# Column offsets loaded in fours into two register sets, and count-matrix evictions spread over four tiles

### What is the reference?

```python
def rgcn_layer(x, W, self_w, b):
    xW = jnp.einsum('ni,rio->rno', x, W)
    msg = xW[edge_type, src]
    agg = jax.ops.segment_sum(msg, dst, num_segments=2500)
    return agg + x @ self_w + b

h = jax.nn.relu(rgcn_layer(x, W1, self_w1, b1))
y = x + rgcn_layer(h, W2, self_w2, b2)
out = (y - mean(y)) / sqrt(var(y) + 1e-5)
```

### What does the change do?

Sixteen registers held the offsets of sixteen tiles, and one load filled all of them between a one-hot and the add that used the first. Now there are two sets of four. A load of four stands behind the add of every fourth tile and fills the set that is used next. The eviction of a count matrix, four chunks one after the other in one tile, becomes one chunk in each of four tiles, beginning one tile earlier; the lengths that place the dense work follow (22 to 24, the gap from 3 to 4). Four words behind the list of offsets are cleared, as the last load reads past its end.

```diff
-    LOAD = 16
+    LOAD = 4
-    LENGTHS = [22, 86, 43, 37, 35, 20]
-    GAP = 3
+    LENGTHS = [24, 86, 43, 37, 35, 20]
+    GAP = 4
-    evac_at = [[n for n in range(len(GROUPS)) if build_slot[ends[n] - 1] + 2 == slot] for slot in range(MIXED[0])]
+    evac_at = [[(n, i) for n in range(len(GROUPS)) for i in range(CHUNKS) if build_slot[ends[n] - 1] + 1 + i == slot]
+               for slot in range(MIXED[0])]
...
+            dve.memset(offset_row[:, TILES:TILES + LOAD], 0).then_inc(s_ends, 1)
...
-            def evacuate(n):
+            def evacuate(n, i):
                 q, g = n // 2, n % 2
-                if g == 0 and q >= 2:
+                if g == 0 and q >= 2 and i == 0:
                     dve.wait_ge(densed, q - 1)
                     dve.wait_ge(pair_out[q % 2], 16 * (q // 2))
-                for i in range(CHUNKS):
-                    dve.wait_ge(shifted, CHUNKS * n + i + 1)
-                    dve.scalar_tensor_tensor(out=pairs[q % 2][:, i * KC:(i + 1) * KC, g, :],
...
+                dve.wait_ge(shifted, CHUNKS * n + i + 1)
+                dve.scalar_tensor_tensor(out=pairs[q % 2][:, i * KC:(i + 1) * KC, g, :],
...
-            offs = [dve.alloc_register(f"offset{j}") for j in range(LOAD)]
+            offs = [dve.alloc_register(f"offset{j}") for j in range(2 * LOAD)]
+
+            def load_offsets(half, t):
+                regs = offs[half % 2 * LOAD:(half % 2 + 1) * LOAD]
+                dve.reg_load(regs, offset_row[0:1, bass.ds(t, LOAD)])
...
+                load_offsets(0, HOT)
...
-                    if j % LOAD == 0:
-                        some = min(LOAD, MIXED[layer] - j)
-                        dve.reg_load(offs[:some], offset_row[0:1, HOT + j:HOT + j + some])
                     dve.wait_ge(multiplied, M0 + T0 + j + 1)
                     dve.wait_ge(added, A0 + T0 + j)
                     if hot_adds:
                         dve.wait_ge(hot_added, hot_adds)
-                    add(product(0, j), dve.snap(offs[j % LOAD], min_val=0, max_val=LIM)).then_inc(added, 1)
+                    add(product(0, j), dve.snap(offs[j % (2 * LOAD)], min_val=0, max_val=LIM)).then_inc(added, 1)
+                    if j % LOAD == 0:
+                        load_offsets(j // LOAD + 1, HOT + j + LOAD)
                     if layer == 0:
-                        for n in evac_at[j]:
-                            evacuate(n)
+                        for n, i in evac_at[j]:
+                            evacuate(n, i)
...
-                        if j % LOAD == 0:
-                            dve.reg_load(offs[:LOAD], offset_row[0:1, bass.ds(c * BODY + (HOT + MIXED[layer] + j), LOAD)])
-                        dve.wait_ge(multiplied, BODY * c + (M0 + T0 + MIXED[layer] + j + 1))
-
-                        dve.wait_ge(added, BODY * c + (A0 + T0 + MIXED[layer] + j))
-                        add(product(1, j), dve.snap(offs[j % LOAD], min_val=0, max_val=N * R)).then_inc(added, 1)
+                        dve.wait_ge(multiplied, BODY * c + (M0 + T0 + MIXED[layer] + j + 1))
+
+                        dve.wait_ge(added, BODY * c + (A0 + T0 + MIXED[layer] + j))
+                        add(product(1, j), dve.snap(offs[j % (2 * LOAD)], min_val=0, max_val=N * R)).then_inc(added, 1)
                         if j % LOAD == 0:
+                            load_offsets(j // LOAD + 1, c * BODY + (HOT + MIXED[layer] + j + LOAD))
```

More of the change, by code:

```diff
@@ L821, in _ @@
             dve.wait_ge(s_tables, LT)
-            dve.wait_ge(s_ends, 2)
+            dve.wait_ge(s_ends, 3)
             stage(src_col, src_now, 0, 0).then_inc(staged, 1)
@@ L898, in spot_tile @@
                                   ALU.is_equal).then_inc(spotted, 1)
-            def evacuate(n):
+            def evacuate(n, i):
                 q, g = n // 2, n % 2
-                if g == 0 and q >= 2:
+                if g == 0 and q >= 2 and i == 0:
                     dve.wait_ge(densed, q - 1)
                     dve.wait_ge(pair_out[q % 2], 16 * (q // 2))
-                for i in range(CHUNKS):
-                    dve.wait_ge(shifted, CHUNKS * n + i + 1)
-                    dve.scalar_tensor_tensor(out=pairs[q % 2][:, i * KC:(i + 1) * KC, g, :],
-                                             in0=turned[i][:, 0:CC].rearrange("p (k c) -> p k c", k=KC), scalar=0.5,
-                                             in1=later[:, i * CC:(i + 1) * CC].rearrange("p (k c) -> p k c", k=KC),
-                                             op0=ALU.mult, op1=ALU.subtract).then_inc(evacuated, 1)
+                dve.wait_ge(shifted, CHUNKS * n + i + 1)
+                dve.scalar_tensor_tensor(out=pairs[q % 2][:, i * KC:(i + 1) * KC, g, :],
+                                         in0=turned[i][:, 0:CC].rearrange("p (k c) -> p k c", k=KC), scalar=0.5,
+                                         in1=later[:, i * CC:(i + 1) * CC].rearrange("p (k c) -> p k c", k=KC),
+                                         op0=ALU.mult, op1=ALU.subtract).then_inc(evacuated, 1)
             at = dve.alloc_register("at")
             hot_at = dve.alloc_register("hot_at")
-            offs = [dve.alloc_register(f"offset{j}") for j in range(LOAD)]
+            offs = [dve.alloc_register(f"offset{j}") for j in range(2 * LOAD)]
+            def load_offsets(half, t):
+                regs = offs[half % 2 * LOAD:(half % 2 + 1) * LOAD]
+                dve.reg_load(regs, offset_row[0:1, bass.ds(t, LOAD)])
             def add_hot(layer, q, adds):
```

### Where does the old version spend its time?

The page is one execution under the profiler, slowest core; times in us unless marked ns, Lnnn a source line. Parts: engine busy times, 40 slices in busy tenths (PEclk is TensorE's granted clock), DMA queues, the critical chain, the costliest instruction groups (busy, mean ns, idle before and its releaser), DMA issues.

```text
span 1390.8 us, 26010 instructions
## 1 busy us (share of the span) xinstructions
PE 1188.1 (85%) x6968; PEld 1034.6 (74%) x6969; DVE 662.5 (48%) x2436; ACT 501.1 (36%) x434; POOL 968.5 (70%) x1030
## 2 busy tenths in 40 slices
PE   2889888889799898989895888888999878889998
PEld 2667666768787787878784888877877777777786
DVE  5655646546444443444433445454435544454342
ACT  5889867655324443222211000032331112121314
POOL 5667766657677676767736777777777777777775
PEclk9899999999869999999995999977999988997999
DMA  7633343443433333334329455333433433343334
GB/s 267 216 92 103 102 145 90 142 137 103 147 111 115 112 116 109 115 109 116 111 59 347 139 188 169 106 106 116 121 113 109 117 112 115 113 117 115 119 112 127
DMA packets 74181, 180.07 MB, mean 129 GB/s; under 512 B 17455, under 2 KB 39565, under 8 KB 72836
## 3 DMA queue, kind: packets, MB, share of 16 engines
q0 software_dynamic: 48384, 132.19, 32.3%
q1 hardware_dynamic: 25732, 47.07, 9.9%
HBM read 160.75 MB, written 14.95 MB: 126 GB/s over the span
## 4 chain that ended last, share of the span: by engine, by line
PE 56%; issue 9%; DVEq 4%; ACT 3%; DVE 3%; DMA 1%; ACTq 1%; POOLq 0%
PE bank L526 24%; PE bank L515 19%; PE bank L554 6%; ACT packed L644 3%; DVEq L1017 3%; PE bank L488 2%; DVE sums L882 2%; PE bank L492 2%; DMA rows<-hidden,src_now 1%; PE bank L619 1%; DVE onehot L878 1%; PE bank L495 1%; PE bank L539 1%; ACTq L639 0%; PE bank L482 0%
## 5 line engine op out<-in xcount | busy, mean ns | idle before, releaser
L526 PE MATMUL bank<-onehot,rows 128*128 128x96 f32 x4032 | 629.0, 299 | 135.4 <-DVE sums L882 69.3
L526 PEld LDWEIGHTS bank<-onehot,rows 128*128 128x128 f32 x4032 | 604.1, 213 | 189.0 <-issue 90.3
L882 DVE TENSOR_TENSOR sums<-sums,bank 128x192 f32 x1028 | 362.9, 353 | 699.8 <-PE bank L526 493.6
L397 POOL DMA_INDIRECT rows<-in_x_dram,src_now x504 | 477.8, 948 | 226.3 <-PE bank L526 107.6
L397 POOL DMA_INDIRECT rows<-hidden,src_now x504 | 477.8, 948 | 180.9 <-issue 104.2
L515 PE MATMUL bank<-weights,packed 128*125 128x256 f32 x1216 | 308.9, 393 | 28.3 <-ACT packed L644 28.3
L878 DVE TENSOR_SCALAR onehot<-bank,key_now 128x96 f32<-128x96 f32 x1012 | 313.7, 311 | 4.5 <-issue 3.0
L515 PEld LDWEIGHTS bank<-weights,packed 128*125 128x125 f32 x1216 | 219.5, 193 | 59.0 <-ACT packed L644 32.9
L703 ACT ACTIVATE sums<-sums,hot_step 128x1921 bf16<-128x1921 int16 x121 | 221.6, 1897 | 46.6 <-PE bank L539 37.5
L554 PE MATMUL bank<-sums 128*128 128x192 f32 (+1 forms) x800 | 193.1, 351 | 12.9 <-DVE sums L882 12.9
L644 ACT ACTIVATE packed<-sums 128x1000 f32 (+1 forms) x76 | 149.0, 2008 | 128.6 <-DVE sums L882 92.1
(11 more groups left out here) (76 smaller groups left out, 253.0 us busy)
## 6 DMA issues: line engine op xcount, KB each, us to landing
pair_dram<-sums SPq DMA_DIRECT2D x5, 1920.0 KB, 7.2
sums<-pair_dram SPq DMA_DIRECT2D x5, 1920.0 KB, 8.6
rows<-in_x_dram,src_now POOLq DMA_INDIRECT x504
rows<-hidden,src_now POOLq DMA_INDIRECT x504
weights<-in_L_gnn_W_dram SPq DMA_DIRECT2D x16, 256.0 KB
sums<-sums SPq DMA_DIRECT2D x4, 850.0 KB, 7.2
own<-in_x_dram SPq DMA_DIRECT2D x20, 125.0 KB
hidden<-result SPq DMA_DIRECT2D x20, 125.0 KB
```

Of the source, the lines that this page charges most:

```text
L397: return pool.indirect_dma_start(out=rows[:, buf, :], out_offset=None, in_=table, in_offset=bass.IndirectOffsetOnAxis(ap=index, axis=0))
L526: mm = pe.matmul(to[:, h, :], rows[:, buf, h * P:(h + 1) * P], onehot[:, oh, :], start=True, stop=True)
L882: return dve.tensor_tensor(part, part, to, ALU.add)
```

### What were the times without the change?

| what | us |
|---|---|
| median of 3 runs (lowest to highest) | 1388.57 (1388.55 to 1391.7) |
| the profiled execution | 1392.83, its span 1390.8 |
| TensorE matmul busy | 1188.1 (85%) |
| GpSimd busy | 968.5 (70%) |
| VectorE busy | 662.5 (48%) |
| ScalarE busy | 501.1 (36%) |
| mean granted TensorE clock | 0.911 |

### What happened to the run time?

New time over old: 0.9712, so faster.

The changed kernel takes 1350.29 us (median of 4 runs, 1348.8 to 1352.23) against 1390.13 us of the kernel before in the same comparison: a ratio of 0.9712, with a 95% interval of 0.9689 to 0.9736, or 39.8 us less. The profiled execution has a span of 1346.8 us. TensorE's matmuls are busy for 1171.7 us, VectorE for 677.8 us, and the mean granted clock is 0.917.

A forecast was written before the change was run, and what follows sets the result against it. GpSimd's gathering, about 1.25 us a tile, was taken to bound the gain, with TensorE allowing about as much in layer 0. The sum: 1388.6 - 40 (layer 0) - 8 (layer 1) = 1341 us, range 1322 to 1366.

The forecast's parts named there:

- The price of a load: VectorE's hole at each load of offsets: about 0.22 us a register, so about 0.7 us for four offsets.
- The rival: VectorE's loads have a large fixed part: four cost as eight, 398 us against 196.8, time about 1439 us; slower: 0.04.
- The count: VectorE's loads of offsets: 252 where there were 63, at 0.7 us each 176 us, hardly less in sum.
- Where the loads stand: A 0.7 us hole behind an add, next two one-hots made and offsets loaded, is mostly shorter than TensorE's remaining work.
- How much TensorE would stand still: TensorE's waits for adds (69.3 us) and one-hots (47.4 us): four fifths of the 116.7 us would go.
- Layer 0: GpSimd's missed gathers would allow about 50 us over this layer, TensorE's idle time about as much; 40 us taken.
- the second limit: TensorE in layer 0, idle for 15, 15 and 10 us in three windows, allows about as much as GpSimd.
- Layer 1: GpSimd already gathers without a stop here; the layer can give back some 8 us, mostly at its end.

### Why was the prediction right, and which steps missed?

The forecast was 1341 us, between 1322 and 1366, and the measured time was 1350.3 us: the direction and the range held, and the sum behind it was wrong in both layers. That the time lies within 10 us of the forecast is partly luck: in the profiled executions layer 0 gave 13 us more than forecast and layer 1 17 us less, and the two errors nearly cancel.

**Main cause.** Loading sixteen offsets at once held VectorE up for about 3.35 us, longer than TensorE had one-hots and product banks in hand; TensorE stopped, its rows came free late and GpSimd, which sets the pace, gathered late. In the kernel before, when the add behind such a hole was through (it began at 909.11 us), TensorE had stood still for 2.02 us:

```profile
909.61 0.66 PE L526 MATMUL bank<-onehot,rows 128*128 128x96 f32 x4 [2.02 <-DVE sums L882]
```

Loads of four stop VectorE for 0.68 us. With the loads alone the kernel took 1361.7 us against 1388.2 us (a ratio of 0.9786, where the whole change has 0.9712), and layer 0 was 41.1 us shorter. Spreading the evictions of count matrices, alone, gave 1383.5 us and 12.1 us of layer 0. Together they took GpSimd's waits for matmuls in layer 0, less the 0.3 us that it spends between any two gathers, from 60 to 10 us.

**The price of a load: right.** The prediction held that it goes by the register, 0.22 us each, and put 0.7 us on four; 0.68 us was measured. On the sequencer a load of sixteen took 3.63 us in the chain before (0.227 us a register) and a load of four 0.97 us (0.24 us). The Trainium skill, "Runtime: NRT & Kernel Launch", section "Instruction fetch mechanics", gives about 200 ns a register even for bulk loads, for the register loads that the runtime makes. The trace agrees to about a fifth, for loads from the on-chip list of offsets. The rival, that four cost what eight cost (1.58 us), is out. The count was slightly off: 63 is the number of waits listed as "issue", while the kernel before makes 64 loads and the changed one 254, where 252 were forecast; the sum does not use it.

**Where the loads stand: the reason was half right.** The prediction's ground was that a short hole behind an add, with one-hots and offsets ready, is covered. The hole's shortness is what counts. With fours loaded in the old place, ahead of the add and into a single set, the kernel took 1337.95 us and layer 0 ended at 676.7 us, against 680.2 us with the change. At that place a load showed as a hole of 0.83 us ahead of its add, among waits for the multiply of 0.6 to 1.9 us ahead of other adds; that such a wait partly hides the load is argued and not shown.

**How much TensorE would stand still: missed.** The prediction expected four fifths of TensorE's 116.7 us of waiting for adds and one-hots to go. It fell to 19.2 + 63.1 = 82.3 us. In layer 0 it went from 63.0 to 25.5 us, three fifths; in layer 1 from 53.7 to 56.8 us, as the turns of the loop brought new waits. They are not all of the miss: in the kernel whose loop was moved by 137 instructions that are never executed, and which has no such stops, 35.2 + 23.9 = 59.1 us were left, so about half went.

**Layer 0: under-sized.** The prediction took 40 us, of the 50 us that it found from how many gathers GpSimd missed; layer 0 gave 53.3 us. The better measure was in the waits: GpSimd's waits for matmuls there, less its own 0.3 us a gather, come to 60 us, and 50 of them went. TensorE, which the prediction took as the second limit at about the same size, did not hold it: in 150 to 250 us its busy time rose from 84.70 to 93.01 us, with 610 matmul records for 522.

**Layer 1: the wrong sign.** The prediction gave it 8 us back, mostly at its end. It had almost nothing to give: GpSimd's waits for matmuls there, less 0.3 us a gather, were 3 us, and 503 steps of 1.253 us from gather to gather (630.3 us) with the 23.6 us from the start of the last gather to the end of the span make 653.9 us, where it took 657.3 us. And it lost 9.3 us, to something that no step thought of. With nine more loads and their address instructions, VectorE's loop of 48 tiles grew from 229 to 247 instructions, its semaphore instructions not counted, and moved in the program; at each of the six turns of layer 1's loop VectorE stopped for 5.8 to 7.1 us, 38.7 us in all, of which 9 to 11 us reached the end. The packets of the instruction queue rose from 31 to 62. The loop of layer 0, as long, had no such stop; its longest without a visible cause is 1.9 us. With 137 instructions that are never executed put ahead of layer 1's loop, the stops went, the packets were 33, layer 1 took 655.9 us and the kernel 1340.4 us, against 1350.3 us. So where the loop lies decides on the stops; that they are the fetching of code is read from the packets.

The Trainium skill, "Runtime: NRT & Kernel Launch", section "Instruction fetch mechanics", says that instructions are refilled in blocks of 256 while an engine holds two of them, and that a taken branch to a block that isn't held stalls until it has come. The trace agrees in that the stops are at the branch and come with instruction packets. By that rule a loop that touches three blocks would have to fetch at each turn. With its 45 semaphore instructions the compiled loop has 292 instructions (274 before), more than one block. As an estimate from the page's 256, with blocks counted from the start of VectorE's compiled program, layer 1's loop touches three blocks with the change (its first and last instructions are 2790 and 3081) and with fours in the old place (2788 and 3079), and both kernels show the stops; it touches two in the kernel before (2689 and 2962) and with the 137 instructions ahead of it (2927 and 3218), and so does layer 0's loop of the change (1656 and 1947), and these show none. Where the blocks begin on the chip was not read from any run, so three blocks stay an inference.

### What carries over to other kernels?

When an in-order engine feeds another that works two or three items ahead, cut what it does between items into pieces shorter than the work in hand; where a piece stands mattered little here. Take the gain from the waits of the engine that sets the pace, layer by layer and less its own issue time, and not from the idle time of the one behind it. After adding instructions to a long loop, look at its turns: idle time without a cause at the branch, with more instruction packets, points to code being fetched, and moving the loop ended it here.

### What was not expected of the hardware?

- At a turn of a loop of 247 VectorE instructions (292 with its semaphore instructions) VectorE stopped for up to 7.09 us, or not visibly, by where the loop lay in the program; 137 instructions that are never executed were worth 10 us of the kernel.
- The same stops may cost less when they fall apart: with two fewer instructions ahead of that loop, in a kernel that also had its loads in the old place, a turn showed 3.84 us and 3.94 us (the second with a load of four in it) with a one-hot between them, and layer 1 took 661.1 us, not 666.6 us. That is one profiled execution of each, and no run tests it alone.
